# Offsets of two norms through ternary weights in two fp32r passes, and the clip of those weights on VectorE

## What was changed

The two offset vectors are loaded into one tile `lnb`. In round 5 of LAST, VectorE makes its high part (a copy rounded to fp32r) and its low part (the difference). The B jobs, which multiplied `lnb` as fp32, now use `ternary_matmul`: for each block of weights one fp32r product with the high and one with the low part, into the same accumulation. The clip of the ternary weights moves from GpSimd to VectorE, directly behind the rounding, in rounds 0 to 3 of LAST.

```diff
--- before.py
+++ after.py
@@ -96,8 +96,8 @@
         scale1 = sb("scale1", [P, NT])
         x_stats = sb("x_stats", [P, NQ, 6])
         x_moments = sb("x_moments", [P, NQ, 2])
-        lnb1 = sb("lnb1", [P, KD])
-        lnb2 = sb("lnb2", [P, KF])
+        lnb = sb("lnb", [P, KD + KF])
+        lnb_hi, lnb_lo = (sb(f"lnb_{s}", [P, KD + KF], F32R) for s in ("hi", "lo"))
 
         mask_causal = sb("mask_causal", [P, 2, 66])
         mask_first = sb("mask_first", [P, 2, P])
@@ -203,6 +203,7 @@
         dve_step = sem("dve_step")
         rounded = sem("rounded")
         tern_ready = sem("tern_ready")
+        lnb_ready = sem("lnb_ready")
 
         dve_chain = sem("dve_chain")
         var_ready = sem("var_ready")
@@ -449,8 +450,8 @@
                                  Wo.rearrange("(p a j d) n -> p a d j n", p=2, a=2, j=REP)[pair, a])\
                       .then_inc(aw_loaded[3], 16)
             with nc.allow_non_contiguous_dma(reason="per-partition vectors of the layer norms"):
-                sp.dma_start(lnb1[:, :], ln1_b.rearrange("(k p) -> p k", p=P)).then_inc(v_loaded, 16)
-                sp.dma_start(lnb2[:, :], ln2_b.rearrange("(k p) -> p k", p=P)).then_inc(v_loaded, 16)
+                sp.dma_start(lnb[:, 0:KD], ln1_b.rearrange("(k p) -> p k", p=P)).then_inc(v_loaded, 16)
+                sp.dma_start(lnb[:, KD:KD + KF], ln2_b.rearrange("(k p) -> p k", p=P)).then_inc(v_loaded, 16)
             sp.dma_start(bias2[:, :], b2.partition_broadcast(P)).then_inc(ffn_loaded, 16)
 
             sp.wait_ge(aw_loaded[3], 64)
@@ -529,12 +530,6 @@
                 pool.wait_ge(f_pow_in, at(b, 1, 0))
                 pool.tensor_tensor(f_r1[:, tiles], f_var[:, tiles], neg_half[:, 0:NQ], ALU.pow).then_inc(f_pow_out, 1)
 
-            def clip_ternary(part):
-                i, h = divmod(part, 2)
-                raw = w_raw[i][:, h * KF * D // 2:(h + 1) * KF * D // 2]
-                pool.wait_ge(rounded, part + 1)
-                pool.tensor_scalar(raw, raw, ROUND + 1.0, ROUND - 1.0, ALU.min, ALU.max).then_inc(tern_ready, 1)
-
             def lay_out_keys(phase, b, blocks, pair, when):
 
                 if blocks.start == 0:
@@ -573,8 +568,6 @@
                         power(b)
                     if has(phase, -1) and d == MOMENT_ROUND:
                         scale_power(b)
-                    if phase == LAST and d in TERN_ROUNDS:
-                        clip_ternary(TERN_ROUNDS.index(d))
 
             def drain():
                 pool.wait_ge(gain_loaded[1], 16)
@@ -811,6 +804,8 @@
                 i, h = divmod(part, 2)
                 raw = w_raw[i][:, h * KF * D // 2:(h + 1) * KF * D // 2]
                 dve.tensor_scalar(raw, raw, wscale[:, i:i + 1], ROUND, ALU.mult, ALU.add).then_inc(rounded, 1)
+                dve.wait_ge(rounded, part + 1)
+                dve.tensor_scalar(raw, raw, ROUND + 1.0, ROUND - 1.0, ALU.min, ALU.max).then_inc(tern_ready, 1)
 
             def lo_part(phase, b, job):
                 kind, i, _ = job
@@ -1002,6 +997,12 @@
                         weight_lo_part(1, 1)
                         weight_lo_part(3, 0)
                         weight_lo_part(3, 1)
+                    if phase == LAST and d == 5:
+                        dve.wait_ge(v_loaded, 32)
+                        dve.tensor_copy(lnb_hi[:, :], lnb[:, :]).then_inc(lnb_ready, 1)
+                        dve.wait_ge(lnb_ready, 1)
+                        dve.tensor_tensor(lnb_lo[:, :], lnb[:, :], lnb_hi[:, :].bitcast(F32), ALU.subtract)\
+                           .then_inc(lnb_ready, 1)
                     if phase == FIRST and d in WO_ROUNDS:
                         weight_lo_part(3, 2 + WO_ROUNDS.index(d))
                     if phase == FIRST and d == SUM_ROUNDS[-1] + 1:
@@ -1131,6 +1132,14 @@
                     pe.transpose(ps_pt[:, 0, 0:P], ident[:, :], ident[:, :])
 
             keep_busy(36)
+
+            def ternary_matmul(dst, terms, first=True, final=True):
+
+                n = len(terms)
+                for i, (a_hi, a_lo, w) in enumerate(terms):
+                    pe.matmul(dst, a_hi, w, start=(first and i == 0), stop=False)
+                    last = pe.matmul(dst, a_lo, w, start=False, stop=(final and i == n - 1))
+                return last
 
             def split_matmul(dst, terms):
                 n = len(terms)
@@ -1238,14 +1247,16 @@
                             src = w_raw[1][:, d * HID + k * P:d * HID + (k + 1) * P]
                         last = pe.transpose(ps[:, n * P:(n + 1) * P], src, ident[:, :])
                 elif kind == "B":
-                    pe.wait_ge(v_loaded, 32)
+                    pe.wait_ge(lnb_ready, 2)
                     pe.wait_ge(*job_done(phase, b, "T", 7 if i >= 2 else 3))
 
-                    lnb, cols = (lnb2, slice(0, D)) if i >= 2 else (lnb1, slice(512 * i, 512 * i + 512))
-                    w, rows = (t2T, range((i - 2) * KF // 2, (i - 1) * KF // 2)) if i >= 2 else (t1T, range(KD))
-                    for k in rows:
-                        last = pe.matmul(ps[:, 0:cols.stop - cols.start], lnb[:, k:k + 1].to_broadcast([P, P]),
-                                         w[:, k, cols].bitcast(F32), start=(k == rows.start), stop=(k == rows.stop - 1))
+                    if i >= 2:
+                        first, ks, w, cols = KD, range((i - 2) * KF // 2, (i - 1) * KF // 2), t2T, slice(0, D)
+                    else:
+                        first, ks, w, cols = 0, range(KD), t1T, slice(512 * i, 512 * i + 512)
+                    last = ternary_matmul(ps[:, 0:cols.stop - cols.start],
+                                          [(*(s[:, first + k:first + k + 1].to_broadcast([P, P]) for s in (lnb_hi, lnb_lo)),
+                                            w[:, k, cols]) for k in ks])
                 else:
                     pair, tile = divmod(i, NQ)
                     last_unit = STEPS * when + PAIR * pair + LAST_WRITER[tile]
@@ -1271,14 +1282,6 @@
                     if phase == PRE and d == 4:
                         keep_busy(10)
 
-            def ternary_matmul(dst, terms, first=True, final=True):
-
-                n = len(terms)
-                for i, (a_hi, a_lo, w) in enumerate(terms):
-                    pe.matmul(dst, a_hi, w, start=(first and i == 0), stop=False)
-                    last = pe.matmul(dst, a_lo, w, start=False, stop=(final and i == n - 1))
-                return last
-
             def transposed(n, t):
                 if active(n, t):
                     pe.wait_ge(hn_ready, n * 4 + (t + 1))
```

## What the kernel has to compute

```python
def layer_norm(x, g, b):
    mu = jnp.mean(x, axis=-1, keepdims=True)
    var = jnp.mean(jnp.square(x - mu), axis=-1, keepdims=True)
    return (x - mu) * jax.lax.rsqrt(var + LN_EPS) * g + b

def ternary_quant(w):
    scale = 1.0 / jnp.clip(jnp.mean(jnp.abs(w)), 1e-05)
    wq = jnp.clip(jnp.round(w * scale), -1.0, 1.0) / scale
    return w + jax.lax.stop_gradient(wq - w)

def ffn(x, ln1_g, ln1_b, w1, b1, ln2_g, ln2_b, w2, b2):     # w1 (1024, 256), w2 (256, 1024)
    h = layer_norm(x, ln1_g, ln1_b)
    h = jnp.einsum('bsd,hd->bsh', h, ternary_quant(w1)) + b1
    h = jax.nn.gelu(h, approximate=False)
    h = layer_norm(h, ln2_g, ln2_b)
    return jnp.einsum('bsh,dh->bsd', h, ternary_quant(w2)) + b2

def attn(X, Wq, Wk, Wv, Wo):      # 16 query heads, 4 key/value heads, head size 64
    Q, K, V = (X @ Wq), (X @ Wk), (X @ Wv)      # in heads; K and V repeated 4 times
    # softmax over causal keys that are in a window of 64 or among the first 4
    P = softmax_masked(Q * 0.125 @ K.T)
    return (P @ V) @ Wo

x = X                                      # (8, 512, 256) float32
x = x + attn(_layernorm(x), Wq, Wk, Wv, Wo)
x = x + ffn(_layernorm(x), ln1_g, ln1_b, w1, b1, ln2_g, ln2_b, w2, b2)
```

## Where the time went without the edit

| | |
|---|---|
| time, median of 3 runs | 650.17 us (649.23 to 650.61) |
| the profiled execution's own time, its span | 648.44 us, 646.6 us |
| TensorE (PE) busy in the span | 620.7 us, 96% |
| VectorE (DVE) busy | 471.2 us, 73% |
| ScalarE (ACT) busy | 503.0 us, 78% |
| GpSimd (POOL) busy | 307.8 us, 48% |
| granted TensorE clock, mean | 0.997 |

### One profiled run, no edit

The page is one execution under the profiler, slowest core; times in us unless marked ns, Lnnn a source line. Parts: engine busy times, 40 slices in busy tenths (PEclk is TensorE's granted clock), DMA queues, the critical chain, the costliest instruction groups (busy, mean ns, idle before and its releaser), DMA issues.

```text
span 646.6 us, 16958 instructions
## 1 busy us (share of the span) xinstructions
PE 620.7 (96%) x4906; PEld 523.7 (81%) x4906; DVE 471.2 (73%) x2313; ACT 503.0 (78%) x1621; POOL 307.8 (48%) x350
## 2 busy tenths in 40 slices
PE   7889999999999999999999999989998999999997
PEld 6767888788787878878788887878677999999886
DVE  7576778668757766875776677566667888888984
ACT  3698776876877787687778678668777999999894
POOL 2252433525344253443424334344336878778774
PEclk9989999999999999999999999999999999999999
DMA  7624001001001000100100010013000000000001
GB/s 204 202 77 137 7 23 31 0 9 46 1 5 29 20 0 11 44 0 5 33 17 0 17 37 0 5 34 93 1 2 2 33 24 32 24 24 32 24 25 43
DMA packets 23602, 21.88 MB, mean 34 GB/s; under 512 B 4928, under 2 KB 22800, under 8 KB 23568
## 3 DMA queue, kind: packets, MB, share of 16 engines
q1 hardware_dynamic: 22752, 19.90, 10.2%
q10 hardware_dynamic: 816, 1.57, 0.6%
HBM read 10.23 MB, written 4.19 MB: 22 GB/s over the span
## 4 chain that ended last, share of the span: by engine, by line
PE 42%; ACT 18%; POOL 15%; issue 13%; DVE 10%; DVEq 1%; POOLq 0%; ACTq 0%
ACT probs L665 13%; POOL q L589 8%; PE ps_job L1138 8%; PE ps_job L1140 7%; PE ps_job L1139 7%; PE ps_y L1187 6%; PE ps_score L1157 5%; PE ps_pt L1168 5%; POOL probs L591 4%; DVE xn L923 2%; POOL scale L595 2%; ACT y_hi L687 2%; DVE probs L883 1%; ACT pt L681 1%; DVE stats L907 1%
## 5 line engine op out<-in xcount | busy, mean ns | idle before, releaser
L665 ACT ACTIVATE probs<-probs,neg_max 120x128 f32<-120x128 f32 (+3 forms) x544 | 206.9, 383 | 109.2 <-DVE neg_max L883 108.9
L562 POOL TENSOR_TENSOR probs<-probs,row_rec 120x512 f32<-120x512 f32 (+1 forms) x144 | 135.0, 958 | 274.6 <-DVE row_rec L894 274.6
L665 ACT ACTIVATION_READ_ACCUMULATOR probs<-probs,neg_max 120x1 f32 (+2 forms) x544 | 102.7, 189 | 0.0
L883 DVE CUSTOM_DVE_ANT_0 probs<-ps_score,mask_block 120x128 f32<-120x128 f32 (+1 forms) x416 | 92.5, 280 | 9.1 <-issue 8.9
L589 POOL TENSOR_TENSOR q<-w_raw,gain 128x1024 f32<-128x1024 f32 x32 | 76.8, 2399 | 36.8 <-ACT w_raw L731 36.8
L1187 PE MATMUL ps_y<-pt,v_all 128*64 128x240 f32 (+3 forms) x576 | 71.3, 368 | 11.3 <-ACT pt L681 5.6
L1138 PE MATMUL ps_job<-wo_hi,y_hi 128*128 128x256 f32 x256 | 77.8, 304 | 0.3 <-DVE x_all L860 0.3
L1157 PE MATMUL ps_score<-kb,q 64*120 64x128 f32 (+3 forms) x1088 | 77.6, 281 | 0.3 <-DVE q L832 0.3
L1157 PEld LDWEIGHTS ps_score<-kb,q 64*120 64x120 f32 (+2 forms) x1088 | 64.3, 180 | 15.4 <-issue 9.9
L1139 PE MATMUL ps_job<-wo_lo,y_hi 128*128 128x256 f32 x256 | 71.6, 280 | 0.0
L1140 PE MATMUL ps_job<-wo_hi,y_lo 128*128 128x256 f32 x256 | 71.5, 279 | 0.0
(11 more groups left out here) (146 smaller groups left out, 1500.7 us busy)
## 6 DMA issues: line engine op xcount, KB each, us to landing
x_all<-in_L_attn_X_dram SPq DMA_DIRECT2D x8, 512.0 KB, 3.6
out_dram<-pt SPq DMA_DIRECT2D x32, 128.0 KB, 1.7
w_raw<-in_L_ffn_w_dram SPq DMA_DIRECT2D x2, 1024.0 KB, 7.3
v_all<-v_st SPq DMA_DIRECT2D x16, 112.0 KB
st_wq<-in_L_attn_Wq_dram ACTq DMA_DIRECT2D x1, 1024.0 KB, 6.6
st_wo<-in_L_attn_Wo_dram SPq DMA_DIRECT2D x4, 256.0 KB, 4.6
v_all<-v_st SPq DMA_DIRECT2D x16, 64.0 KB
v_all<-v_all SPq DMA_DIRECT2D x56, 4.0 KB
```

The costliest lines, as they stand in the source:

```text
L562: pool.tensor_tensor(p, p, row_rec[0:un.rows, un.slot, 0:2 * un.groups].unsqueeze(2) .to_broadcast([un.rows, 2 * un.groups, un.keys]), ALU ...
L665: last = act.activation(p, p, ACT.Exp, scale=-1.0, bias=neg_max[0:un.rows, un.slot, 2 * r + g:2 * r + g + 1], accum_out=row_sum[0:un.rows, ...
L883: last = dve.tensor_tensor_reduce(probs[0:un.rows, u // 2 % 3, un.slot, group, 0:un.keys], ps_score[g][0:un.rows, col:col + un.keys], mask ...
```

## Measured

Run time went up by 0.76%.

The changed kernel takes 655.12 us, the median of 6 runs (652.71 to 657.01), against 650.06 us (649.23 to 650.61, 6 runs) before: the ratio is 1.0076, with a 95% interval of 1.0061 to 1.0090. It is 5 us slower. The profiled execution is the slowest of the six (657.01 us, span 655.2 us, mean granted clock 0.987); that of before was 648.44 us. What follows breaks down these 8.6 us of span, and the runs further down tell which parts belong to the change.

What follows compares the result with a forecast made beforehand. The last batch, about 418 to 475 us, was taken as bound mostly by TensorE, with stretches through VectorE and ScalarE. Products -2.38, round 1 clip +1.41, rounds 2 and 3 +0.4 gave -0.6 us: 649.6 us, range 647.8 to 651.8.

Steps and rivals of the forecast that it cites:

- the clips: Last batch on VectorE: round 0 hidden, up to 1.41 us added in round 1, 0.4 us allowed for rounds 2 and 3.
- the split of the offsets: Last batch on VectorE, behind the reciprocals: called small, with no time counted in the sum.
- the step that failed first: B products on TensorE's chain in the last batch: 1.58 us saved in the first two jobs, 0.80 in the last, together 2.38.
- The wait for ScalarE that stood at 1.38 us: TensorE idles 1.38 us behind the third B job, before the next outputs, so that job's saving counted as nothing.
- The saving of the last job: Last B job on TensorE's chain: 8 records fall from 1.73 to 0.93 us, saving 0.80 us.
- the two times of the rounding: Rounding a quarter on VectorE takes 0.70 us, 1.41 us while GpSimd works; a clip has the same shape.
- The strongest rival named ahead: Last batch: four clips at 1.41 us delay maxima and exponentials 5.6 us, against 2.4 saved: 653.4 us; chance of slower 0.25.

## Afterwards

### Why the prediction was wrong

The forecast was 649.6 us, no change; the kernel took 655.12 us, above its range. Four losses add up, and the gain that was to pay for them did not reach the time. The largest cause that a run isolates is the new place of tiles in SBUF, which was not in the forecast: the kernel before with only the tiles of the changed one took 651.66 us against 649.87 us, about 1.7 us of the 5. The other three are a lower TensorE clock behind the shorter products, the clips, and the split of the offsets.

- **Most of the saving was not on the path (the step that failed first).** The forecast counted 2.38 us of the products with the offsets (B jobs) on TensorE's path: 1.58 us for the first two jobs and 0.80 us for the last, because the chain of waits ran through them. The sizes were right: passes over 512 columns start 0.23 us apart, and the first two jobs fall from 3.44 to about 1.9 us. The place of the first two was wrong. With the products alone changed, the two rounds in which the first three jobs run (a round is one of the nine steps of a batch) took 6.10 and 8.73 us, as before the change (6.09 and 8.73 us), and the same with every product made twice. The wait for ScalarE that stood at 1.38 us grew to 2.4 us, and others appeared behind the first two jobs. VectorE's timeline of the kernel before already shows why:

```profile
458.46 0.17 DVE L892 TENSOR_SCALAR row_rec<-row_sum 128x8 f32<-128x8 f32 x1 [0.95 <-ACT probs L665]
...
460.20 1.46 DVE L1073 SCALAR_TENSOR_TENSOR f_xm<-x_all,f_mean,gain 128x256 f32<-128x256 f32 x2
461.59 1.39 DVE L855 SCALAR_TENSOR_TENSOR xn<-ps_job,winv,xn 128x512 f32<-128x512 f32 x2
...
465.65 0.67 DVE L899 TENSOR_TENSOR y_lo<-ps_y,y_hi 128x496 fp32r<-128x496 f32 x1 [0.62 <-ACT y_hi L687]
```

  From 458.46 to 465.03 us VectorE (moments, centred rows, biases, maxima) works without a wait for TensorE; what it waits for on either side is ScalarE. With the products alone changed, these waits of VectorE are the same to 0.01 us. So VectorE and ScalarE set the pace, although the chain was drawn through TensorE. The saving of the last job was real: TensorE ran from there to the next outputs without a wait, 3.12 us in place of 3.89 us. In that profile the clock took it back. With nothing else changed, the kernel took 650.49 us against 649.87 us. In the times the 0.77 us are not seen: at a mean clock of 0.997 four executions with the products alone took 649.3 to 650.0 us, and nine of the kernel before 648.6 to 650.0 us.
- **Shorter work brought the clock down.** The forecast had no term for this. All five profiled kernels with the products made once show a half-clock stretch (1.2 GHz) that begins between 469.7 and 473.1 us, behind TensorE's idle time; none of the four others does (the kernel before, the clips alone, the tiles alone, the products made twice). The timed executions agree: 17 of 33 of the first kind had a mean granted clock of 0.992 or less, and 1 of 65 of the second. In the profile of the kernel after, the stretch of 6.8 us makes the last full round before the ring ends (round 7 to 8) last 6.54 us in place of 5.30 us, and the rest of the kernel another 0.8 us (175.6 us against 174.8 us with the same tiles at full clock). These 2 us are what is left when the 0.77 us saved by the last job are set against it; the stretch itself cost about 2.8 us, an estimate from their sum. In the run with the products alone it lasted 3.4 us and cost about 1.6 us, against the same 0.77 us saved. Not every execution has so much of it: one of the changed kernel ran at a mean clock of 0.997 and took 652.71 us, still 2.7 us above the median before, which is close to the tiles and clips together. The section "What's actually happening" of "TensorE: Matmul & The Clock Gate" in the Trainium skill says that a monitor sets the gate of the array's clock by how busy the array has recently been; by that rule, the trace agrees: the clock fell behind the waits of 0.5 and 2.4 us that the shorter products left, and it stayed up where the same products were made twice and the last wait was 0.97 us.
- **The clips were about the right size.** The forecast gave 1.8 us for all four, 1.41 us of it in round 1. With only the clips moved the rounds up to round 5 took 2.05 us more and the kernel 650.96 us against 649.33 us, ratio 1.0017. The way there differed: rounds 1, 2 and 3 each took 1.3 to 1.4 us more, not round 1 alone, and 1.97 us came back from round 4 to 5. Round 0 hid its clip, as forecast.
- **The split was called small; it costs 1.08 us.** Two instructions on ten columns took 0.88 and 0.96 us, directly behind the reciprocals that start GpSimd on the probabilities. Moved ahead of the reciprocals they took 0.16 and 0.17 us, and the round was back at 6.10 us. Being behind the reciprocals was the argument for calling them harmless; it was what made them dear. The same holds for the clips: 1.00 to 1.41 us where GpSimd was already multiplying, 0.68 us when it was idle. The forecast read the two times of the rounding, 0.70 and 1.41 us, as GpSimd idle and GpSimd working. GpSimd worked beside all four: in rounds 0 and 2 the rounding started about 0.17 us ahead of GpSimd's product and took 0.70 us, and in rounds 1 and 3 it started about 0.18 us behind it and took 1.41 us. The Trainium skill says in "SBUF — State Buffer", section "Who interferes with whom", that copies, casts and tensor-scalar instructions of VectorE can take a port pair that it shares with GpSimd, that whoever issues first has the pair for its whole instruction while the other is blocked, and that a VectorE instruction with two inputs in SBUF, as the subtraction of the split, contends with GpSimd's reads too; these durations agree with it.
- **The tiles cost 1.7 us, and nobody looked at them.** The diff merges two small tiles and adds two of ten columns in the middle of the allocation. The kernel before with only those tiles, two of them never used, took 651.66 us against 649.87 us: ratio 1.0026, interval 1.0014 to 1.0039, that is 0.9 to 2.5 us. Four tiles of the feed-forward loop take 19.42 us in place of 19.31 us, and a middle ring batch 56.05 us in place of 55.93 us; with the new tiles allocated last, both loops were back (19.31 and 55.96 us). The five profiled kernels with the new tiles take 56.03 to 56.07 us for each of five middle batches, and the four without 55.93 to 55.98 us; so a few hundredths of a microsecond have another cause. For some operands TensorE's starts are 1 to 3 ns further apart on average: from the low part of `y` to the next high part 117.8 ns in place of 116.1 ns in the feed-forward loop, and 234.7 ns in place of 231.5 ns between two of the projection products in the ring. That the places of the operands behind the new tiles do it is the reading that is left, since apart from these places no instruction differs; which tile and which address matter was not tried.

Set against each other for the profiled execution: 2.5 us were lost before the last batch, 2.07 us by the clips, 1.08 us by the split, 1.24 + 0.8 us by the half clock behind the products (less what the last job saved), and 0.9 us by the tiles in the feed-forward loop. These make the 8.6 us of that execution; the medians are 5.06 us apart. Of the 2.5 us, 0.7 us were lost in the middle batches by the tiles and 1.7 us in the first batch. That took 56.9 us in place of 55.2 us, with a half-clock stretch of 6.8 us from 46.4 us in place of one of 3.4 us from 41.7 us. Two other kernels with the same tiles and the same code up to there took 55.6 us for it, so most of it is not the tiles'; what sets it was not settled. In timed runs alone, by their ratios, tiles 1.7 us and clips 1.1 us are seen, and products 0.6 us, which is not clear of noise (0.9998 to 1.0019); the 1.6 us that are left fit the split and the longer half-clock stretch, which no timed run has isolated.

The strongest rival named ahead, all four clips delaying the exponentials by 5.6 us at 1.41 us each, came near in time (653.4 us) but is not what happened: with the clips made free by an earlier place, the kernel still took 654.14 us.

Open is a second half-clock stretch, near 430 us, in five of the nine profiled kernels, behind an idle stretch of 1.5 to 1.8 us of TensorE that all have. It made the way from round 2 to 3 last 6.8 us in place of 5.4 us where no clip hid it. It comes ahead of the B products, so their execution can't bring it; but the five are among the six kernels with fp32r products, and none of the three with fp32 products has it. One profile of each doesn't tell whether that is chance, and why some executions have it was not settled.

### What to carry to other kernels

A chain of waits that runs through an engine doesn't price a saving there: look at the timeline of the engine that comes next, and whether it waits for this work at all. Here VectorE worked on without a wait beside the first two jobs, and their saving was lost; behind the last job TensorE itself ran on, and its saving held. On TensorE the saved time may come back as a wait and then as half a clock. Place short VectorE instructions where GpSimd is idle, or ahead of its start, not directly behind the instruction that starts it. Add new small tiles at the end of the allocation, and compare loops that the change doesn't touch; when they move, time the tiles alone.

### What the hardware showed beyond what was expected

- The place of tiles in SBUF changes TensorE's pace with the same instructions: 19.31 against 19.42 us for four tiles of the feed-forward loop, which is 0.6%, and 0.26% of the kernel in timed runs (0.14 to 0.39%).
- A VectorE conversion of ten columns took 0.16 us alone and 0.88 us when it started behind GpSimd's product of the probabilities. A rounding of 1024 columns took 0.70 us when it started about 0.17 us ahead of such a product, and 1.41 us when it started about 0.18 us behind one.
- Shorter products in front of waits of 0.52 and 2.45 us were followed by the lower of the two clock levels (1.2 GHz) for 3.4 to 6.8 us, and making the same products twice, in place of the time saved, kept the upper one in that stage.
